# Four visits' one-hot matrices from one VectorE instruction in a graph-attention kernel

**Profiler page.** The page is one execution under the profiler, slowest core; times in us unless marked ns, Lnnn a source line. Parts: engine busy times, 40 slices in busy tenths (PEclk is TensorE's granted clock), DMA queues, the critical chain, the costliest instruction groups (busy, mean ns, idle before and its releaser), DMA issues.

```text
span 6481.0 us, 165241 instructions
## 1 busy us (share of the span) xinstructions
PE 4197.5 (65%) x20857; PEld 3585.4 (55%) x20858; DVE 3577.5 (55%) x13807; ACT 1924.7 (30%) x6115; POOL 4578.4 (71%) x4824
## 2 busy tenths in 40 slices
PE   7788778888886535656655556653666655556655
PEld 7777777777775424444444444543444444444444
DVE  4455554555556735555555555573555555555557
ACT  2333443344433312222222222221222222222224
POOL 5677777777777277777777777727777777777772
PEclk6566675666655655555555555565555555555555
DMA  7444444444443122222223222212222223222232
GB/s 203 125 132 133 138 145 127 132 135 135 133 126 101 55 80 82 81 81 81 81 81 90 86 81 81 82 54 80 81 81 81 81 81 89 87 81 81 81 88 59
DMA packets 301567, 633.97 MB, mean 98 GB/s; under 512 B 124785, under 2 KB 175633, under 8 KB 300977
## 3 DMA queue, kind: packets, MB, share of 16 engines
q0 software_dynamic: 154064, 315.68, 18.5%
q1 hardware_dynamic: 85609, 201.68, 9.2%
q10 hardware_dynamic: 61304, 111.49, 5.4%
HBM read 604.92 MB, written 23.54 MB: 97 GB/s over the span
## 4 chain that ended last, share of the span: by engine, by line
POOL 44%; PE 27%; issue 19%; DVE 6%; ACT 1%; DMA 1%; DVEq 1%; ACTq 0%; POOLq 0%; SPq 0%
POOL ring L541 44%; PE bank L742 11%; PE bank L621 7%; PE bank L630 5%; PE bank L685 2%; ACT ring L982 1%; DVE hot L1326 1%; DVE nodes L1082 1%; DVE nodes L1321 0%; DVE stats L1090 0%; DMA tnat<-tcol 0%; DVEq L1321 0%; DVE hbuf L1135 0%; DVE ring L1292 0%; DVE bmax L1271 0%
## 5 line engine op out<-in xcount | busy, mean ns | idle before, releaser
L541 POOL DMA_INDIRECT ring<-table,ixs x4783 | 4545.4, 950 | 1756.1 <-issue 1666.6
L742 PE MATMUL bank<-ring,hot 128*128 (+1 forms) x9672 | 2632.9, 440 | 514.6 <-DVE hot L1326 254.4
L742 PEld LDWEIGHTS bank<-ring,hot 128*128 128x128 f32 x9672 | 2154.6, 313 | 745.8 <-issue 710.7
L1321 DVE TENSOR_TENSOR nodes<-nodes,bank 128x134 f32 x4836 | 1425.1, 295 | 1379.6 <-PE bank L742 965.8
L982 ACT ACTIVATE ring<-ring,wcol (+1 forms) x4836 | 1452.7, 388 | 149.7 <-DVE ring L1292 136.9
L1326 DVE TENSOR_SCALAR hot<-iota_row,rdcol 128x128 f32<-128x128 f32 x4836 | 1379.3, 305 | 68.8 <-issue 34.6
L970 ACT ACTIVATE wrow<-diff 62x128 f32<-62x128 f32 x81 | 25.0, 309 | 3335.3 <-DVE diff L1280 3279.3
L685 PE MATMUL bank<-dsplit,hot_t 128*128 x4836 | 683.1, 183 | 329.9 <-issue 84.8
L685 PEld LDWEIGHTS bank<-dsplit,hot_t 128*128 128x128 bf16 x4836 | 531.3, 118 | 604.8 <-issue 529.0
L697 PE MATMUL bank<-ident,scol 128*62 128x128 f32 (+1 forms) x81 | 31.8, 393 | 908.8 <-DVE scol L1239 908.8
L621 PEld LDWEIGHTS bank<-vcol,eat 128*128 128x128 f32 (+1 forms) x3136 | 593.0, 281 | 6.2 <-issue 5.7
(11 more groups left out here) (201 smaller groups left out, 1462.1 us busy)
## 6 DMA issues: line engine op xcount, KB each, us to landing
rdall<-rdrows SPq DMA_DIRECT2D x158, 992.0 KB
ring<-table SPq DMA_DIRECT2D x6400, 0.5 KB
ea<-in_edge_attr ACTq DMA_DIRECT2D x197, 512.0 KB
ring<-table,ixs POOLq DMA_INDIRECT x4783
traw<-tnat SPq DMA_DIRECT2D x1488, 1.5 KB
table<-hbuf SPq DMA_DIRECT2D x36, 256.0 KB, 2.3
strow<-struct SPq DMA_DIRECT2D x80, 77.5 KB
tirow<-tirows SPq DMA_DIRECT2D x54, 93.0 KB
```

The costliest lines, as they stand in the source:

```text
L541: p.indirect_dma_start(ring[:, h * G + k, 0:ROW], None, table, bass.IndirectOffsetOnAxis(ixs[:, h, k:k + 1], 0))\
L742: t.matmul(visit_sum(u), hot[:, u % 8, :], ring[:, bass.ds(h * G + q * HG + u, 1), :], start=True, stop=True)\
L1321: v.tensor_tensor(own, own, visit_sum(u), ALU.add)\
```

**Old kernel.**

| | us |
|---|---|
| time, median of 3 (lowest, highest) | 6492.57 (6491.95, 6498.44) |
| the profiled execution: its own time / its span | 6482.78 / 6481.0 |
| GpSimd busy | 4578.4 (71%) |
| TensorE matmul busy | 4197.5 (65%) |
| VectorE busy | 3577.5 (55%) |
| ScalarE busy | 1924.7 (30%) |

**Task.**

```python
h = h_in @ Wl
a = (h @ asl)[src_f] + (h @ adl)[dst_f] + ea_f @ (Wel @ ael)
a = jnp.where(a > 0, a, 0.2 * a)
m = jax.ops.segment_max(a, dst_f, num_segments=n)
ea = jnp.exp(a - m[dst_f])
denom = jax.ops.segment_sum(ea, dst_f, num_segments=n)
alpha = ea / denom[dst_f]
out = jax.ops.segment_sum(h[src_f] * alpha[:, None], dst_f, num_segments=n) + bl
```

**Patch.** VectorE makes the four (or three) one-hot matrices of a batch by one `tensor_tensor` whose two operands are broadcast, in place of one `tensor_scalar` each. Before, four matrices are made ahead and then one between each two additions; after, a batch's matrices are made at the start (batch 0) or after the second addition of the batch before. TensorE waits for `hot_made` once in a batch instead of once in a visit.

```diff
-                                pe.wait_ge(s["hot_made"], gv + 1)
+                                if u == b0:
+                                    pe.wait_ge(s["hot_made"], (g * 2 + q) * NBT + bi + 1)
                                 pe.wait_ge(s["weighted"], gv + 1)
...
-                        def one_hot(u):
-
-                            v.tensor_scalar(hot[:, u % 8, :], iota_row[:, :],
-                                            rdcol[:, bass.ds(first + q * HG + u, 1)], None, ALU.is_equal)\
-                                .then_inc(s["hot_made"], 1)
-                        for u in range(LEAD):
-                            one_hot(u)
+                        def one_hots(bi):
+
+                            b0, n = BATCH[bi]
+                            v.tensor_tensor(hot[:, b0 % 8:b0 % 8 + n, :], iota_row[:, :].unsqueeze(1).broadcast_to([P, n, P]),
+                                            rdcol[:, bass.ds(first + q * HG + b0, n)].unsqueeze(2).broadcast_to([P, n, P]),
+                                            ALU.is_equal).then_inc(s["hot_made"], 1)
+                        one_hots(0)
                         for bi, (b0, n) in enumerate(BATCH):
                             for u in range(b0, b0 + n):
-                                if u + LEAD < HG:
-                                    one_hot(u + LEAD)
                                 if u >= 2:
                                     accumulate(u - 2)
+                                if u == b0 + 1 and bi + 1 < NBT:
+                                    one_hots(bi + 1)
```

**Forecast.** The prediction took GpSimd's gathers to bound layers 1 and 2 and TensorE's path to bound layer 0. Its sum was 6492.6 + 18.5 + 2.5 - 5 = about 6508 us, between 6486 and 6526.

**Effect.** The kernel needs nearly the same time, 0.39% more.

The changed kernel takes 6497.89 us (median of 20 runs, 6491.06 to 6506.88) against 6478.26 us (20 runs, 6467.67 to 6498.44): a ratio of 1.0039, 95% interval 1.0026 to 1.0051, so slower by about 0.4%. The profiled execution took 6493.24 us; its span is 6491.4 us, 10.4 us over that of before. The two profiled executions thus lie closer together than the medians: what follows sums to the 10.4 us between them, and not to the ratio.

A forecast was written before the change was run, and what follows sets the result against it.

The forecast's parts named there:

- +18.5 us in layer 0: At the 44 half starts of layer 0's superblocks with edges, the first visit comes about 0.42 us later: +18.5 us.
- +2.5 us behind the layers' last gathers: The last halves of each layer, behind the last gather, add some 2.5 us.
- -5 us in the gathers of layers 1 and 2: If tensor_scalar disturbs the gathers and tensor_tensor does not, some 5 us come back in layers 1 and 2.
- The price of four matrices: At the start of each half, making four matrices (512 columns) first takes VectorE about 0.7 us.
- What the change removes is mostly free time: On VectorE, single one-hots sit between additions that wait anyway, and one instruction per batch still fits VectorE's waits for TensorE.
- The gathers run into full slots in layer 0: In layer 0 a superblock takes 84.15 us, longer than its gathers' 77.5 us, so TensorE's path sets the length.
- TensorE's fewer waits gain nothing: On TensorE, fewer waits gain nothing where the matrices are ready; no size given.

**Why the prediction was right in its total and wrong in its reasons.**

The forecast was 6508 us between 6486 and 6526, 15 us over before; measured were 6498 us and +0.39%, some 20 to 25 us. The direction and the range held, by luck. The forecast was a sum of +18.5 us in layer 0, +2.5 us behind the layers' last gathers and -5 us in the gathers of layers 1 and 2. Between the two profiled executions these were -21.6, -14.0 and +46.0 us: every term had the wrong sign, and their errors cancelled.

- **The main cause of the slower time, missed.** The change replaces 4836 tensor_scalar instructions of 128 columns by 1248 tensor_tensor instructions of up to 512 columns whose two inputs both lie in SBUF. A gather that GpSimd begins while one of them runs is held for most of what is left of it: such gathers of layers 1 and 2 took up to 1.46 us instead of 0.94 us. All gathers took 968 instead of 950 ns in the mean, and the gather streams of layers 1 and 2, which set those layers' length, grew from 3976.9 to 4022.9 us. With the change's order and its single wait kept and only the four tensor_scalar put back, they took 3973.4 us, and the kernel took 0.9966 of the time before instead of 1.0039 (each against the kernel before run beside it): the instruction alone costs about 0.7%, some 47 us. Its profiled execution was 49.1 us shorter than the changed kernel's.
- **"Some 5 us come back from the gathers" was the step that failed.** The prediction looked at the 6 to 10 ns by which the mean gather was over its usual 0.94 us, took tensor_scalar to cause them and tensor_tensor not to. The first half was right: in layers 1 and 2 of the kernel before, gathers took 17.9 us in sum over 944 ns each, and 10.5 us of it fell on the 501 that began while a tensor_scalar one-hot had over 100 ns to run. The second half failed. The 4836 additions of the kernel before are tensor_tensor too and hold no gather (begun during one, 944 ns in the mean), but they have one input in PSUM. A tensor_tensor with both inputs in SBUF is another case: at 128 columns and 286 ns it already brought the gathers to 956 ns and the gather streams of layers 1 and 2 up by 16.4 us; two matrices at a time brought 36.5 us and four 46.0 us. (The additions differ from the one-hots in the arithmetic and the broadcast operands as well; these were not varied.) The Trainium skill, "SBUF — State Buffer", section "Who interferes with whom", says that a VectorE instruction with two SBUF inputs contends with a GpSimd instruction that reads SBUF. By that rule, the trace agrees if the gathers, which take their indices from SBUF, count as such readers: 968 against 950 ns. The same section infers that tensor_tensor leaves the writing of DMA descriptors alone; these gathers are held by it all the same, and the measurement decides; whether the reading of the indices or the writing of the descriptors is what waits, no run here shows.
- **"+18.5 us in layer 0 from the later first visit" was right as a term and wrong as a consequence.** The price of four matrices, about 0.7 us, was right (686 ns). TensorE's pauses at the half starts did grow, by 0.58 and 0.50 us, 23 us over the 43 starts. The step that failed was to hold the rest of TensorE's path constant. Its granted clock in 220 to 1860 us rose from 0.62 to 0.67, and its busy time for the same work fell by 97 us in layer 0's edge part (the 22 superblocks beside which it also multiplies edge features), which became 58 us shorter. With TensorE's single wait alone put into the kernel before, the ratio was 0.9951; with VectorE's order alone 0.9972. Bringing the first visits forward in the changed kernel gave nothing back (1.0087). All three are ratios to the kernel before.
- **"What the change removes is mostly free time" failed behind the last gathers.** The forecast added 2.5 us for these stretches. They became 14 us shorter: up to the last additions VectorE was busy 22.7 us less in them. One profile of each kernel shows this; no run isolates it.
- **"The gathers run into full slots in layer 0" held only before.** Their waits for slots fell from 71.8 to 13.3 us, and the chain of 1000 to 1200 us moved from TensorE to the gathers (75.4%). So the layer could not use the whole gain, and the held gathers cost time there too; its last gather began 21.6 us earlier, against 43.0 us earlier with tensor_scalar in the same order.
- **"TensorE's fewer waits gain nothing" was wrong** for the same reason. Put in alone, the single wait made the kernel 0.5% faster, and TensorE's clock over whole runs rose from 0.549 to 0.5635.

What stays open is why later and fewer starts bring TensorE a higher clock. Each kernel has one profile. In these, its time at 2.4 GHz in the edge part was 433 and 427 us where it idled 314 and 319 us there (the kernel before, and that with single tensor_tensors), 522 at 325 us (VectorE's order alone), 543 at 341 us (the earlier first visit), 571 and 587 at 353 and 354 us (two matrices at a time, and the changed kernel), 631 at 361 us (the single wait alone) and 611 at 366 us (four tensor_scalar in the changed order). More idle time and more full clock go together; which of them brings the other was not isolated. What the clock is worth the runs do show. In the kernel before, timed 29 and 23 times, the clock over the whole run lay between 0.536 and 0.559, and the time fell by some 40 us for each 0.01 more (correlation -0.92 and -0.96): that goes with its wide spread, 6419 to 6513 us in these runs. In the changed kernel's 20 runs, at 0.553 to 0.566, the time did not follow the clock (0.07), as its chain of waits in layer 0, on the gathers, would have it.

**What to carry to other kernels.**

Where GpSimd issues indirect DMAs at the pace that sets the time, count a VectorE instruction by what it holds, not only by its own length: here 324 us less of VectorE's busy time made the kernel slower, because fewer, longer tensor_tensors with two SBUF inputs held the gathers. Compare the mean and the maximum of the untouched engine's instructions before and after; the median does not show it. Split such a change into its operation and its order before it is dropped: here the order and the single wait are worth having (0.9966 together, 0.9951 the wait alone) and the operation is not. And add up a forecast's terms against the trace even where its total came out.

**What the runs showed of the hardware that was not expected.**

- A gather that starts 50 to 500 ns after a 512-column tensor_tensor with two SBUF inputs waits for its rest, up to 1425 ns in the mean against 944; one that starts with it or up to 150 ns before it takes 944 to 955 ns. The additions, tensor_tensors with one input in PSUM, did not hold gathers (945 ns). The cost depends on when the instruction falls: with 43% instead of 27% of the long ones starting 50 to 500 ns ahead of a gather, the spans of layers 1 and 2 grew by 74 instead of 46 us.
- Four tensor_scalar of 128 fp32 columns back to back (305 ns in the mean) left the mean gather at 950 ns. A single tensor_scalar that began 500 to 600 ns after a gather was itself longer, 433 ns in the mean against a median of 281; a tensor_tensor of 128 columns was not (285 ns).
- TensorE's clock in 220 to 1860 us was granted at 0.67 to 0.69 of 2.4 GHz in kernels where it idled 353 to 366 us in the edge part, at 0.65 and 0.66 where it idled 325 and 341 us, and at 0.62 where it idled 314 and 319 us. At 0.67 to 0.69 it was busy 90 to 121 us less than before for the same work.
